# Local bias table built from eight slabs, gates' products in fp32r parts, and new orders of five engines

### What is the reference?

```python
# x: 32 images of 16x16 tokens, 256 channels, fp32
x = x + window_attention(_gn(x))            # shifted 8x8 windows, 16 heads of 16
    # logits = cosine(q, k) * scale
    hcpb = relu(table @ cpb_w1.T + cpb_b1) @ cpb_w2.T          # 225 offsets (15x15) x 16 heads
    bias = hcpb.reshape(-1, HEADS)[idx].reshape(N, N, HEADS)   # idx: offset of query and key
    logits = logits + 16.0 * sigmoid(bias)                     # N = 64 tokens of a window
    # mask of the shifted windows, softmax, @ v, @ Wo + bo
t = _to_tokens(x)
t = t + causal_attention(_ln_t(t))          # 256 tokens of an image
t = t + _L1_ffn_ref(_ln_t(t))
    gates = softmax(einsum('bsh,eh->bse', x, gate_w) + gate_b)
    top_gates, top_idx = top_k(gates, 2)                       # of 8 experts
    expert_out = einsum('bsh,eoh->bseo', x, expert_w) + expert_b
    # result: sum over the top 2 of top_gates * selected expert_out
```

### What does the change do?

The table is built from eight slabs: ScalarE's exponential writes the eight shifted forms itself, eight transposes put them into 120 partitions (T3), VectorE copies them to SBUF, and sixteen products with windows of the identity (T6) put each slab where the queries want it, for both windows at once. The DMA and VectorE's eight copies are gone. In E2t the gates are transposed with three copies of each, in partitions 0, 32 and 64; the last copy becomes the low part, and one fp32r product with rows of high, low and high parts of `expert_b` replaces the fp32 product. All five lists have a new order, with P2 and P3 (the splitting of the later weights) further back, T1 to T3 further ahead, and expert products between E1c, E2t and E2s; `FILL` is changed as well. The diff, without declarations:

```diff
@@ -83,35 +83,35 @@
 ORDER = {engine: [(name, int(pair)) for name, pair in (item.split(".") for item in order.split())] for engine, order in {
 "tensor": """
-        G1.0 G2a.0 G2b.0 G1.1 G3a.0 G2a.1 G2b.1 G3b.0 G3c.0 T1.0 T4.0 T2.0 G3d.0 G3a.1 G3b.1 G4q.0 G3c.1 G4k.0 G3d.1
-        M0.0 M1.0 M2.0 M3.0 T3.0 Mr.0 Ws0.0 G4q.1 G4k.1 Ws1.0 Wv0.0 M0.1 M1.1 M2.1 M3.1 Ws2.0 Wt0.0 Wv1.0 Ws3.0 Mr.1
-        Wv2.0 Wv3.0 Wt1.0 Wt2.0 Wt3.0 WOt.0 Ws0.1 WOp.0 Ws1.1 Wv0.1 Ws2.1 L1t.0 Wv1.1 Ws3.1 Wt0.1 L2.0 Wt1.1 LM1a.0
-        LM1b.0 Wv2.1 LM1c.0 Wv3.1 Wt2.1 Wt3.1 LM2a.0 WOt.1 LM2b.0 LM1r.0 LM2c.0 WOp.1 S10.0 S11.0 V10.0 S12.0 V11.0
-        S13.0 L1t.1 LM2r.0 V12.0 V13.0 S20.0 LT1.0 S21.0 V20.0 S22.0 V21.0 L2.1 S23.0 LM1a.1 V22.0 LM1b.1 LM1c.1 LM2a.1
-        LM2b.1 V23.0 LM1r.1 LT2.0 LM2c.1 LOt.0 S10.1 LOp.0 LM2r.1 S11.1 V10.1 S12.1 V11.1 S13.1 E1a.0 V12.1 V13.1 S20.1
-        LT1.1 S21.1 E1b.0 S22.1 V20.1 V21.1 E1c.0 S23.1 V22.1 X0.0 V23.1 E2s.0 LT2.1 X1.0 LOt.1 X2.0 LOp.1 X3.0 X4.0
-        E1a.1 X5.0 E1b.1 X6.0 E1c.1 X7.0 E2s.1 X0.1 X1.1 X2.1 X3.1 X4.1 X5.1 X6.1 X7.1
+        G1.0 G2a.0 G2b.0 G1.1 T1.0 G3a.0 G2a.1 T2.0 G2b.1 G3b.0 G3c.0 G3d.0 G3a.1 G3b.1 T3.0 T4.0 T6.0 G4q.0 G4k.0 G3c.1
+        G3d.1 M0.0 M1.0 M2.0 M3.0 Mr.0 Ws0.0 G4q.1 G4k.1 Ws1.0 M0.1 Wv0.0 M1.1 M2.1 Ws2.0 Wv1.0 Ws3.0 M3.1 Wt0.0 Mr.1
+        Wt1.0 Wv2.0 Wv3.0 Wt2.0 Wt3.0 WOt.0 Ws0.1 WOp.0 Ws1.1 Wv0.1 Ws2.1 L1t.0 Wt0.1 Wv1.1 Ws3.1 L2.0 Wt1.1 Wv2.1
+        LM1a.0 LM1b.0 Wv3.1 Wt2.1 Wt3.1 LM1c.0 WOt.1 LM2a.0 LM1r.0 S10.0 LM2b.0 V10.0 S11.0 LM2c.0 WOp.1 S12.0 V11.0
+        S13.0 V12.0 LM2r.0 V13.0 S20.0 LT1.0 S21.0 V20.0 S22.0 V21.0 L1t.1 S23.0 V22.0 V23.0 L2.1 LT2.0 LM1a.1 LM1b.1
+        LM1c.1 LM2a.1 LM2b.1 LM1r.1 LM2c.1 LOt.0 S10.1 LM2r.1 S11.1 LOp.0 V10.1 S12.1 V11.1 S13.1 V12.1 E1a.0 V13.1
+        S20.1 LT1.1 S21.1 E1b.0 S22.1 V20.1 V21.1 E1c.0 S23.1 X0.0 E2t.0 V22.1 V23.1 E2s.0 LT2.1 X1.0 LOt.1 X2.0 LOp.1
+        X3.0 X4.0 E1a.1 X5.0 E1b.1 X6.0 E1c.1 X0.1 X7.0 E2t.1 X1.1 E2s.1 X2.1 X3.1 X4.1 X5.1 X6.1 X7.1
     """,
     "scalar": """
-        G1.0 P1.0 G2b.0 G1.1 G3a.0 G2b.1 G3b.0 G3c.0 T2.0 G3d.0 G3a.1 G3n.0 T2x.0 G3b.1 G4q.0 G4k.0 G3c.1 G3d.1 G4o.0
-        Mr.0 G3n.1 Ws0.0 G4q.1 G4k.1 Ws1.0 Wv0.0 Ws2.0 Wv1.0 P2.0 P3.0 Ws3.0 Mr.1 Wv2.0 G4o.1 Wv3.0 WOt.0 Ws0.1 Ws1.1
-        L1n.0 Wv0.1 Ws2.1 L1t.0 Ws3.1 Wv1.1 L2.0 Wv2.1 Wv3.1 WOt.1 LM1r.0 S10.0 S11.0 L1n.1 S12.0 Q1a.0 S13.0 L1t.1
-        LM2r.0 Q1b.0 S20.0 S21.0 S22.0 Q2a.0 L2.1 S23.0 Q2b.0 LM1r.1 LOt.0 S10.1 LM2r.1 S11.1 E1n.0 S12.1 S13.1 Q1a.1
-        E1a.0 Q1b.1 S20.1 S21.1 E1b.0 S22.1 E1c.0 S23.1 Q2a.1 E2s.0 Q2b.1 LOt.1 E1n.1 E1a.1 E1b.1 E1c.1 E2s.1
+        G1.0 P1.0 G2b.0 G1.1 G3a.0 G2b.1 T2.0 G3b.0 G3c.0 G3d.0 T2x.0 G3n.0 G3a.1 G3b.1 G4q.0 G4k.0 G3c.1 G3d.1 G4o.0
+        Mr.0 G3n.1 Ws0.0 G4q.1 G4k.1 Ws1.0 G4o.1 Wv0.0 Ws2.0 Ws3.0 Wv1.0 Mr.1 Wv2.0 Wv3.0 P2.0 WOt.0 Ws0.1 Ws1.1 L1n.0
+        Wv0.1 Ws2.1 L1t.0 Wv1.1 Ws3.1 L2.0 Wv2.1 Wv3.1 WOt.1 LM1r.0 S10.0 S11.0 S12.0 Q1a.0 S13.0 L1n.1 LM2r.0 Q1b.0
+        S20.0 S21.0 S22.0 L1t.1 S23.0 Q2a.0 P3.0 Q2b.0 L2.1 LM1r.1 LOt.0 S10.1 S11.1 LM2r.1 S12.1 E1n.0 S13.1 Q1a.1
+        E1a.0 Q1b.1 S20.1 S21.1 E1b.0 S22.1 E1c.0 Q2a.1 S23.1 E2t.0 Q2b.1 LOt.1 E1n.1 E1a.1 E1b.1 E1c.1 E2t.1
     """,
     "vector": """
-        G1.0 G2a.0 G2b.0 P1.0 G3x.0 G1.1 G2a.1 G2b.1 G3x.1 T0.0 T1.0 G3a.0 T4.0 G3b.0 G3c.0 T2.0 G3d.0 G3s.0 G3n.0 G3a.1
-        T3.0 G3b.1 G4b.0 G4q.0 M0.0 G4l.0 G3c.1 M1.0 G3d.1 M2.0 M3.0 T5.0 G3s.1 G3n.1 Ws0.0 G4b.1 G4q.1 G4l.1 M0.1 M1.1
-        M2.1 M3.1 Ws1.0 Wt0.0 Ws2.0 P3.0 Ws3.0 Wt1.0 Wt2.0 Wt3.0 P2.0 WOt.0 WOp.0 Ws0.1 L1n.0 Ws1.1 L1t.0 Ws2.1 Wt0.1
-        Wt1.1 L2.0 Ws3.1 LM1a.0 LM1b.0 LM1c.0 Wt2.1 Wt3.1 LM2a.0 WOt.1 LM2b.0 LM2c.0 WOp.1 L1n.1 L1t.1 LT1y.0 L2.1
-        LM1a.1 LM1b.1 LM1c.1 LM2a.1 LM2b.1 LT2y.0 LM2c.1 LOt.0 LOp.0 E1n.0 E1a.0 LT1y.1 E1c.0 E2y.0 LT2y.1 X0.0 X1.0
-        LOt.1 X2.0 LOp.1 E1n.1 X3.0 X4.0 E1a.1 X5.0 E1c.1 X6.0 X7.0 E2y.1 X0.1 X1.1 X2.1 X3.1 X4.1 X5.1 X6.1 X7.1
+        G1.0 G2a.0 G2b.0 P1.0 G3x.0 G1.1 T1.0 G2a.1 G2b.1 T0.0 G3x.1 G3a.0 T2.0 G3b.0 G3c.0 G3d.0 G3s.0 G3n.0 T3.0 T4.0
+        T5.0 G3a.1 G3b.1 G4b.0 G4l.0 G4q.0 G3c.1 G3d.1 M0.0 M1.0 M2.0 M3.0 G3s.1 G3n.1 Ws0.0 G4b.1 G4q.1 G4l.1 M0.1 M1.1
+        M2.1 Ws1.0 Ws2.0 M3.1 Ws3.0 Wt0.0 Wt1.0 Wt2.0 Wt3.0 WOt.0 Ws0.1 P2.0 WOp.0 L1n.0 Ws1.1 L1t.0 Ws2.1 Wt0.1 Wt1.1
+        L2.0 Ws3.1 LM1a.0 LM1b.0 Wt2.1 Wt3.1 LM1c.0 WOt.1 LM2a.0 LM2b.0 LM2c.0 WOp.1 L1n.1 LT1y.0 L1t.1 L2.1 LT2y.0
+        LM1a.1 LM1b.1 LM1c.1 LM2a.1 LM2b.1 LM2c.1 LOt.0 P3.0 LOp.0 E1n.0 E1a.0 LT1y.1 E1c.0 E2l.0 E2y.0 LT2y.1 X0.0 X1.0
+        LOt.1 X2.0 LOp.1 E1n.1 X3.0 X4.0 E1a.1 X5.0 X6.0 E1c.1 X0.1 E2l.1 X7.0 E2y.1 X1.1 X2.1 X3.1 X4.1 X5.1 X6.1 X7.1
     """,
     "gpsimd": """
-        P3.0 E0.0 E0.1
+        P3.0 E0.0
     """,
     "sync": """
-        T5.0 R.0 R.1 X1.0 X3.0 X5.0 X7.0 X1.1 X3.1 X5.1 X7.1
+        R.0 R.1 X1.0 X3.0 X5.0 X7.0 X1.1 X3.1 X5.1 X7.1
     """,
 }.items()}
 POSITION = {engine: {item: n for n, item in enumerate(order)} for engine, order in ORDER.items()}
...
@@ -123,8 +123,8 @@
-FILL = {("LM1b", 1): 4, ("LM2b", 0): 16, ("S23", 0): 4, ("Ws0", 1): 6, ("Ws1", 0): 2}
-USES = {"G1": 1, "G3a": 1, "G3b": 1, "G3c": 1, "G3d": 1, "T1": 1, "T2": 1, "T3": 1, "T4": 1, "G4q": 1,
+FILL = {("LM1b", 1): 8, ("LM1c", 1): 4, ("LM2a", 0): 12, ("M0", 1): 4, ("M1", 0): 2, ("S10", 0): 2, ("Ws0", 1): 6}
+USES = {"G1": 1, "G3a": 1, "G3b": 1, "G3c": 1, "G3d": 1, "T1": 1, "T2": 1, "T3": 1, "T4": 1, "T6": 1, "G4q": 1,
...
@@ -296,13 +299,15 @@
         coords = res[1][0:2, 0, 0:REL * REL]
         work = [b[:, NT * D:2 * NT * D].rearrange("p (t d) -> p t d", t=NT) for b in (qkf0, qkf1)]
-        gT = [b[:, NT * D:NT * D + TOK] for b in (qkf0, qkf1)]
+        gT = [nc.alloc_sbuf_tensor_at(f"gT{p}", [P, TOK], F32R, offset=base + 4 * NT * D) for p, base in enumerate(qkf_base)]
+        g_wide = ring[:, 0, 0:NT * P].rearrange("p (t n) -> p t n", t=NT)
         w1, b1, w2 = work[1][0:2, 0, 0:P], work[1][:, 1, 0:1], work[1][:, 2, 0:HEADS]
         hid = res[1][:, 1, 0:REL * REL]
         bv_cols = work[1][:, 3, :].rearrange("p (c m) -> p c m", c=CT)
         by_column = res[1][0:HEADS, :, :].rearrange("h a b -> h (a b)")[:, 0:WIN * REL * WIN].rearrange(
             "h (c n) -> h c n", c=WIN)
-        tab = res[0][0:HEADS, :, 0:REL * REL]
+        by_row = res[0][0:REL * WIN, 3, 0:WIN * HEADS]
+        tab = res[0][0:HEADS, 0:3, 0:REL * REL]
         bo_b = res[1][:, 2, :]
         xw = [oT[:, :, :].rearrange("p a b -> p (a b)").rearrange("p (t d) -> p t d", t=NT),
               ring[:, 0].rearrange("p (t d) -> p t d", t=NT)]
...
@@ -371,18 +376,13 @@
             sp.wait_ge(pads_ready, 4)
             for dst, src in ((identb[:], c_identb), (causal_q[:], c_causal_q), (causal_k[:], c_causal_k), (tri[:], c_tri),
-                             (eb[0:EXPERTS], expert_b), (gb[:], gate_b), (graw[:], gate_w.rearrange("c p e -> p c e"))):
+                             (eb[0:EXPERTS], expert_b), (eb[32:32 + EXPERTS], expert_b), (eb[64:64 + EXPERTS], expert_b), (gb[:], gate_b), (graw[:], gate_w.rearrange("c p e -> p c e"))):
                 sp.dma_start(dst, src).then_inc(later_loaded, 16)
             def run(phase, i):
-                if phase == "T5":
-
-                    b, c = BUF["T3", 0, 0]
-                    wait(sp, free[b], c + 1)
-                    sp.dma_start(ebias[NW:P], ebias[0:NW]).then_inc(table_doubled, 16)
                 if phase == "R":
-                    b, c = BUF["T3", 0, 0]
+                    b, c = BUF["T6", 0, 0]
                     wait(sp, free[b], c + 1)
                     if i == 1:
                         sp.wait_ge(bias_ready, 2)
...
@@ -416,11 +416,15 @@
                     pool.wait_ge(w_high, len(W_CHUNKS) + 1)
                     pool.tensor_tensor(g_l[:], graw[:], g_h[:].bitcast(F32), ALU.subtract).then_inc(g_low, 1)
+                    pool.wait_ge(g_low, 1)
+                    pool.wait_ge(eb_high, 1)
+                    pool.tensor_tensor(eb_rows[32:64], eb[32:64], eb_rows[32:64].bitcast(F32), ALU.subtract).then_inc(eb_ready, 1)
+
                 if phase == "E0":
-                    b, c = BUF["E1a", i, 0]
-                    wait(pool, full[b], c + 1)
-                    pool.memset(gT[i], 0.0).then_inc(S["gt_zero"], 1)
+                    pool.wait_ge(eb_ready, 1)
+                    wait(pool, ofull[1], at(OFULL[1], "Wv3", 1, 1))
+                    pool.memset(ring[:, 0, 0:NT * P], 0.0).then_inc(wide_zero, 1)
             walk("gpsimd", run)
...
@@ -455,6 +459,7 @@
                     if phase == "P3":
                         act.wait_ge(later_loaded, 16 * LATER)
                         act.activation(g_h[:], graw[:], ACT.Copy).then_inc(w_high, 1)
+                        act.activation(eb_rows[:], eb[:], ACT.Copy).then_inc(eb_high, 1)
                 if phase == "T2":
                     b, c = BUF["T2", 0, 0]
...
@@ -465,7 +470,9 @@
                 if phase == "T2x":
                     act.wait_ge(prep_v, 3)
```

(95 more changed lines are left out.)

### What does the profiler show before the change?

How to read it: one execution, slowest core, us unless ns; L and a number is a source line. 1 busy time by engine, 2 the same in 40 slices (tenths; PEclk the granted TensorE clock), 3 DMA queues, 4 the chain that set the end, 5 groups by cost and what they waited for, 6 DMA issues and landing times.

```text
span 309.4 us, 7482 instructions; the slowest of 8 cores (303.6 to 309.4 us)
## 1 busy us (share of the span) xinstructions
PE 263.4 (85%) x3276; PEld 193.7 (63%) x3276; DVE 183.2 (59%) x411; ACT 119.4 (39%) x231; POOL 4.8 (2%) x14
## 2 busy tenths in 40 slices
PE   0468968998996798796998999968999989897995
PEld 0357755775464666584656778535767678666884
DVE  2485778657727537606878431387542467849775
ACT  1446467048077454634121865601386401110000
POOL 4000000000000000000000000000000000000000
PEclk9999998559555589988599999987999999999999
DMA  6991000050000000000000000000000000000100
GB/s 127 283 314 48 2 0 3 2 172 2 2 2 2 2 2 3 2 2 0 2 3 0 4 2 0 2 0 2 3 2 2 2 0 19 17 17 1 35 18 34
DMA packets 5888, 8.81 MB, mean 28 GB/s; under 512 B 1844, under 2 KB 4768, under 8 KB 5600
## 3 DMA queue, kind: packets, MB, share of 16 engines
q1 hardware_dynamic: 5408, 8.18, 9.0%
q10 hardware_dynamic: 288, 0.13, 0.3%
q0 software_dynamic: 160, 0.02, 0.0%
HBM read 7.02 MB, written 1.05 MB: 26 GB/s over the span
## 4 chain that ended last, share of the span: by engine, by line
PE 65%; DVE 20%; ACT 7%; DMA 4%; issue 3%; SPq 0%; DVEq 0%; ACTq 0%
PE p L995 25%; PE p L1375 4%; DVE lm L925 4%; DMA w_raw<-in_w_all 4%; PE p L1357 3%; PE p L1297 3%; ACT ring L606 3%; PE p L1346 2%; PE p L1013 2%; DVE res L716 2%; PE p L1216 2%; PE p L1281 2%; PE p L1034 2%; PE p L1206 2%; PE p L1313 2%
## 5 line engine op out<-in xcount | busy, mean ns | idle before, releaser
L716 DVE SCALAR_TENSOR_TENSOR res<-p,gates,res 128x256 f32<-128x256 f32 x64 | 30.8, 483 | 6.9 <-PE p L995 4.5
L925 DVE TENSOR_REDUCE lm<-p 128x4 f32<-128x1024 f32 (+1 forms) x24 | 28.1, 1219 | 9.1 <-PE p L1216 9.1
L588 ACT ACTIVATE split_buf<-p 128x768 f32<-128x768 f32 x32 | 24.2, 808 | 17.6 <-PE p L1357 16.1
L995 PE MATMUL p<-w_h,s_h 128*128 128x256 f32 (+1 forms) x80 | 26.2, 328 | 2.7 <-DVE s_l L798 2.7
L606 ACT ACTIVATE ring<-p 64x512 f32<-64x512 f32 x32 | 18.9, 591 | 24.9 <-PE p L1297 24.6
L995 PE MATMUL p<-w_h 128*128 128x512 f32 x64 | 25.7, 402 | 0.9 <-DVE res L716 0.9
L995 PE MATMUL p<-w_l,s_h 128*128 128x256 f32 (+1 forms) x80 | 25.5, 319 | 0.0
L995 PE MATMUL p<-w_h,s_l 128*128 128x256 f32 (+1 forms) x80 | 25.5, 319 | 0.0
L995 PE MATMUL p<-w_h,w_l 128*128 128x512 f32 x64 | 25.0, 390 | 0.0
L995 PE MATMUL p<-w_l,w_h 128*128 128x512 f32 x64 | 24.9, 389 | 0.0
L995 PEld LDWEIGHTS p<-w_h,s_h 128*128 128x128 f32 x80 | 16.1, 202 | 4.7 <-issue 3.5
(11 more groups left out here) (235 smaller groups left out, 541.2 us busy)
## 6 DMA issues: line engine op xcount, KB each, us to landing
w_raw<-in_w_all SPq DMA_DIRECT2D x4, 512.0 KB, 10.0
w_raw<-in_w_all SPq DMA_DIRECT2D x2, 1024.0 KB, 12.9
res<-in_x_nat SPq DMA_DIRECT2D x2, 512.0 KB, 4.6
out<-res SPq DMA_DIRECT2D x8, 128.0 KB, 1.7
oT<-in_x_win SPq DMA_DIRECT2D x1, 512.0 KB, 6.5
ring<-in_x_win SPq DMA_DIRECT2D x1, 512.0 KB, 12.5
ebias<-ebias SPq DMA_DIRECT2D x1, 256.0 KB, 3.1
pick<-in_c_pick SPq DMA_DIRECT2D x1, 128.0 KB, 6.2
```

Of the source, the lines that this page charges most:

```text
L588: act.activation(ring_l[:, 2 * (m % 2) + s], pb[b][:].rearrange("p (h c) -> p h c", h=2)[:, :, 0:384], ACT.Exp).then_inc(free[b], 1)
L716: v.scalar_tensor_tensor(res[i][:, t, :], pb[b][:, D * k:D * k + D], gates[i][:, 4, t, e:e + 1], res[i][:, t, :], ALU.mult, ALU.add).then_ ...
L925: v.tensor_reduce(dst, src, AX.X, ALU.max).then_inc(free[b], 1)
L995: o = pe.matmul(dst, lhs[a](k), rhs[b](k), start=first and n == 0, stop=n == len(terms) - 1, skip_group_check=not first)
```

### What were the times without the change?

| what | value |
|---|---|
| time, median of 3 runs | 309.73 us (309.5 to 312.93) |
| profiled execution | 311.24 us; span of its slowest core 309.4 us |
| busy share of TensorE products, weight loads | 85%, 63% |
| busy share of VectorE, ScalarE, GpSimd | 59%, 39%, 2% |
| chain that ended last, by engine | PE 65%, DVE 20%, ACT 7%, DMA 4%, issue 3% |

### What did the forecast say?

TensorE, busy 85% of the span, was taken as the bound, so only work or gaps removed from its order counted. The terms summed to about 9.7 us, taken as 8 for new waits: 301.5 us, range 295 to 307.

### Did it help?

Run time went down by 6.9%.

The changed kernel took 289.75 us (median of 4, lowest 289.23), beside 310.63 us for the kernel before: a ratio of 0.9313, 95% interval 0.9237 to 0.9389. That is 21 us less, where 8 were forecast. In one of the four executions of the changed kernel, and in some of most other kernels here, the cores of one die ran at a lower clock and the time was longer (304.84 us in that one); ratios and comparisons leave such executions out. The span of the profiled execution fell from 309.4 to 287.6 us.

The account below looks back on a forecast made before the run.

Parts of the forecast that it names:

- the new orders elsewhere: New phase orders outside the table, splitting and gates, with 38 warm-up products instead of 32: unknown, within 2 us either way.
- a raise of the clock: Half clock from 54 to 70 and 77 to 108 us; fewer gaps may raise it, not counted.
- The table: Bias table ahead of first query transposes: 3.52 and 1.47 us go, products cost 2 to 4; net gain about 2.5 us.
- push-back: The table's products start only after the normalization wait and push the first query transposes back by 2 to 3 us.
- The splitting of the weights: Ahead of the second local values (Wv1), moving VectorE's weight splitting to later gaps removes TensorE's wait: 2.8 us gained.
- The gates' products: Gates' fp32 products, 2.01 us in each pair, fall to about 0.5 us as part products: 3 us over two pairs.
- the waits for the copy: TensorE's waits for the gates' copy ahead of the gates' products get covered by expert products: 1.4 us more.
- The warm-up products: 38 instead of 32, put together with the new orders elsewhere: effect unknown, within 2 us either way.

### Why was the prediction right in direction and far too small?

- **The main cause: the granted clock of the window stage.** The change saved 21 us, and the largest part, 9.4 us where 2.8 were forecast, lies between the first pair's first window scores and the second pair's: 47.6 us before and 38.2 after, on the mean of eight cores. TensorE ran about as many products there, at a mean granted clock of 0.58 before and 0.87 after; on the slowest core it was busy for 41.71 and for 32.70 us, and not busy for 6.4 us in both. What the clock alone is worth was measured within one run: with the old warm-up products (products without use, `FILL`) in the changed kernel, one core took 40.7 us for this stretch at 0.75 and another 35.6 us at 0.95, with the same list of instructions. At that rate, 5.1 us for 0.20, the step from 0.58 to 0.87 is worth some 7 of the 9.4 us, as an estimate. The other large parts are 6.1 us from the first projections to the first scores, where the new table was to bring 2.5, and 4.2 us from the gates on (without four cores of the kernel before whose clock was 0.81 there), where 4.4 were forecast.

- **The step that failed: the new orders elsewhere, put at "unknown, within 2 us either way", and a raise of the clock left uncounted.** The page before showed half clock from 54 to 70 and from 77 to 108 us; the prediction named it and gave it no price. What the runs single out is that the second pair's window maxima are spread among the first pair's scores and values: with the maxima in one piece again (and six warm-up products less) the changed kernel took 297.28 us, 7.5 us more, and its slowest core needed 45.4 us for the stretch at 0.62. On the mean of eight cores the stretch took 43.2 us so, and 37.2 us with the maxima spread and those six away as well (two stand ahead of another phase instead). The order of this stage does not do it alone: put into the kernel before, with the splitting moved, it left five of eight cores at 0.61 and 44 us, and the whole at 307.93 us (ratio 0.993). Why those five stayed behind is not shown. The clock at which a core enters the stage is not enough: seven of the eight ran the first score phase and the transposes behind it at 0.50, for 9.2 us, and two of these seven then ran at 0.93 and took 29 us for the rest, as quick as the quickest core of the changed kernel; and with the maxima in one piece in the changed kernel four cores entered at full clock and ran the rest at 0.60 to 0.69, in 36 to 39 us.

- **The table: a gain of 2.5 us was forecast, by 5 us of transposes and copies less 2 to 3 us of push-back.** The price of the products was right, the gain was too small. The sixteen products took 1.97 us, at the low end of the estimate. The push-back came too: the first query transposes start 4.6 us behind the start of the normalization, instead of 1.4. But the normalization starts 5.15 us earlier (36.84 instead of 41.99 us), among other things because the new order takes the table's other phases out from between the first pair's projections, where they held TensorE for 3 us. The stretch from the first maxima to the first scores fell from 12.4 to 7.4 us; with the new table alone in the kernel before it took 9.9, so about half of this came with the other orders. That run shows what the table costs without them: TensorE waited 4.3 us for the copy behind the normalization, the clock fell to half, the products took 3.68 us, the first maxima came 5.7 us later, and nothing was gained (311.49 us in one execution, beside 309.5). The table pays by the order around it.

- **The splitting of the weights: 2.8 us forecast, from one wait, which was misread.** The prediction had TensorE wait ahead of the second window values for VectorE, which split weights before it multiplied by the table. The wait stood ahead of the third values, and VectorE's product for these was done 9 us before; what came last was ScalarE's copy of the second pair's maxima out of the same buffer, behind ScalarE's own part of the splitting and the last exponentials. With the splitting alone moved, 1.6 of the 2.8 us stayed on the slowest core. The window stage was 4.7 us shorter there on the mean of one execution, but the kernel took 308.62 us (ratio 0.9978, interval 0.9946 to 1.0011): six of eight cores stayed at 0.61 or 0.62, and 1.5 us went back behind the stage. So the forecast gain was no gain by itself.

- **The gates' products: 3 us and 1.4 us of waits forecast.** This step held. The products went from 2.01 to 0.72 us in the first pair (0.5 was forecast), the waits for the copy ahead of them are gone, and the two stretches from the gates' logits on are shorter by 2.1 and 2.8 us, with the other orders of that part in it. Of the 2.8, 0.7 are a clock of 0.81 on four cores of the kernel before, for 10 us; 4.2 us are left in all. On the slowest core of each the clock was full there (0.99 or 1.00), so durations added up nearly as forecast.

- **The direction was partly luck.** Of the 9.7 us that the prediction added up, the table's 2.5 and the splitting's 2.8 gave nothing clear of noise when each was put alone into the kernel before. The gates' 4.4 stand; much of the rest of the 21 us came from the clock, which was left uncounted.

- **The warm-up products: their number was counted, not their place.** The new ones in the kernel before made it slower by 0.6%; the old ones in the changed kernel cost 7.6 us. There, sixteen of them ahead of a late maximum of the causal attention ran in a stretch at 0.62 and lay on the chain with 5.74 us, where the new places show twelve with 2.76 us. The new ones ahead of the window maxima bought nothing in the changed kernel: with them the window stage took 38.2 us, with the old set 37.2. In the kernel before, with the maxima in one piece, the new set did shorten this stage, from 47.6 to 44.3 us, and the causal attention grew by 4.5.

- **What stays open.** Which part of what comes ahead of the window stage, the table or the new orders of the projections, is needed for its clock was not separated, nor why cores with the same program part. The changed kernel was not run with the splitting put back, with the maxima in one piece and the six warm-up products kept, or with no warm-up product in the window stage at all; nor was the causal attention's new order (0.5 us on the mean) run alone.

The Trainium skill, in "TensorE: Matmul & The Clock Gate", section "HAM oscillation — how this bites in real kernels", says that waits for data between bursts of products send the clock back to half, again and again. With the new table alone in the kernel before, the trace agrees for the fall: TensorE was nearly idle from 38.0 to 43.4 us, and the clock was 0.62 over the 8 us behind it. The half clock of the window stage is not of that kind: in the kernel before, TensorE was busy there for 41.71 of 48.10 us at 0.57.

### What carries over to other kernels?

Where the granted clock is half for tens of microseconds, price it first: compare two cores, or two runs, that have the same instructions at different clocks, and count that beside the work removed. Try spreading phases of many small products among phases of large ones, and try it together with the other changes, since one change may pay only behind another. Where the profile puts a wait down to an engine, see whether that engine's work was long done. Read all cores, because the slowest sets the time and cores of one execution can sit at either clock with the same program.

### What did the runs show of the hardware?

- Cores of one execution, with the same instructions, settle differently: with the window stage's new order in the kernel before, three cores ran it at 0.82 or 0.83 in 36.6 to 38.5 us and five at 0.61 in 44.0 or 44.1 us, and none lay between.
- A busy TensorE can stay at half clock: 9.20 of 9.20 us busy at 0.50 in that run, with scores and transposes in turn. What follows can differ all the same: from there one core went on at 0.93 and another at 0.64, with the same instructions.
- Transposes follow the clock like products: eight of 128x128 in fp32 took 1.02 us at 1.00 in the changed kernel, and 1.90 us with the new table alone, in a stretch at 0.62.
- A clock between the two levels: on the four cores of one die of the kernel before, and nowhere else in the profiled executions, stretches of 4 to 5 and of 10 us were granted 0.81, from 258 to 261 us and from 287 to 290 us on.
